# High part of the first feed-forward's items rounded by ScalarE in place of VectorE; context transfers from SyncE, denominators first

## The chip, the cores and the metric

The kernel runs on one core of a Trainium2 chip. TensorE is PE in the profile, VectorE DVE, ScalarE ACT, GpSimd POOL, SyncE SP. The metric is device microseconds of one execution.

## What is computed

Input x is 2 batches of 1024 tokens with 128 features. Two layers follow, each an attention and a feed-forward, each wrapped as "x plus the layer norm of a block applied to the layer norm of x":

```
x = x + _layernorm(_L0_attn_ref(_layernorm(x), ...))   # causal, 16 heads of 8
x = x + _layernorm(_L0_ffn_ref(_layernorm(x), ...))    # silu(x Wg^T) * (x Wu^T), times Wd^T, hidden 384
x = x + _layernorm(_L1_attn_ref(_layernorm(x), ...))   # not causal, 16 heads of 8
x = x + _layernorm(_L1_ffn_ref(_layernorm(x), ...))    # 16 experts, 4 per token, and 2 shared ones, hidden 128
```

Attention is softmax(q k / scale) v, so each head's context is a weighted sum of v divided by the sum of the weights, the denominator.

## The kernel before

There are four attention instances: 0 and 1 are the causal layer for batch 0 and 1, 2 and 3 the other layer. Each goes through 8 pairs of heads; a pair is 9 chunks of scores in the causal layer and 16 in the other. Per chunk PE makes the scores into one of two PSUM buffers, ACT takes the exponential into a ring of six tiles (`prob`), POOL masks the diagonal blocks of causal chunks, and PE multiplies with v into one PSUM bank, whose columns hold context and denominator side by side (v carries a one per head). At a pair's end that bank is emptied into `o_all`, by DVE or by ACT (`take_results`; in instance 1 always by ACT, in the step of the third chunk of the next pair). When all pairs of an instance are out, two DMAs bring the contexts of `o_all` into `ctxT`, and two the denominators into `denT`. DVE takes the reciprocal and multiplies, half of the tokens at a time (`project`), PE projects, and DVE goes on with residual and norms.

Everything that does not belong to an instance's own attention is threaded beside it: the feed-forward of batch 0 beside instance 1, that of batch 1 beside instance 2, the preparation of q, k, v of the next instance, and so on. Each engine's program is written out in its own order. PE and ACT carry a generator of side work and step it at most once per chunk, when the chunk's number has reached the number it asked for; within a chunk PE issues the scores of the chunk two ahead, the value matmuls of the chunk two behind, then its side step, and ACT the exponential, then (where it falls due) the emptying of the bank, then its side step. DVE steps its own between the pairs. Engines meet only by semaphores, and each waits in the order of its program.

A feed-forward of a batch has 6 items, 2 halves of 512 tokens by 3 thirds of the hidden width. For an item PE makes the gate and the up bank (three matmuls each, on high and low parts of a split number), ACT takes tanh of the gate (`tanh_of_gate`), DVE multiplies (1 + tanh) with the gate (semaphore `opened`) and then with the up bank (`h`). The product is split again: its high part rounded (`h_hi`, semaphore `hi`), its low part the difference (`h_lo`, `lo`), and PE adds three matmuls to the down bank. The next item's gate matmul overwrites the gate bank and so waits for `opened`, its up matmul for `h`. After three items DVE copies the down bank (`sum_out_of_bank`), PE transposes it, and DVE takes statistics. In the first feed-forward DVE makes both parts, in the second DVE the high and POOL the low part. In the last stage, the experts, ACT rounds and POOL subtracts.

SP issues most loads, among them the rows of q and k of the next instance into the tiles `qaug` and `kaug` in three groups of pairs, 13 DMAs a group (6 of k, 6 of q, one row of shifts). Group 0 goes before the stores of the context, groups 1 and 2 after them.

Of the kernel before, what the change touches and what calls it, by code (L numbers as in the profile page):

```python
# [21 lines left out]
NH2 = N // HALF  # L22
# [122 lines left out]
def build(nc, x_in, attn0_w, attn1_w, attn1_m, rows_in, consts_in, ffn_in, moe_in, router_in, pick_in, out):  # L145
    ctx = ExitStack()
    with ctx:
# [163 lines left out]
                    load_rows(eng, qaug, qpart[:, i, :], g, s)  # L311


        def store_heads(eng, i, first, target, stored):

            eng.wait_ge(sem("o_taken"), (i + 1) * PAIRS)
            if i:
                eng.wait_ge(sem("proj_ps"), NH2 * i)
            quarters = QUARTERS[CAUSAL[LAYER[i]]]
            for tile in range(NH2):  # L320
                one, two = (quarters.index((tile, block)) for block in range(2))
                eng.dma_start(target[:, :].rearrange("p (f q) -> p f q", q=QUARTER)[:, one:two + 1:two - one, :],  # L322
                              o_all[2 * VW * tile + first:2 * VW * (tile + 1):V_STEP, :, :]).then_inc(stored, 16)

        @block.sync
        def _(sp):
# [30 lines left out]
            def by_groups(i):  # L357

                sp.wait_ge(sem("k_step", i), 3)
                sp.wait_ge(sem("q_step", i), 4)  # L360
                sp.wait_ge(sem("shift_ready"), i + 1)
                load_group(i, 0)
                store_heads(sp, i - 1, 0, ctxT, sem("ctx_stored"))
                for g in range(1, len(GROUPS)):
                    load_group(i, g)

# [11 lines left out]
            sp.dma_start(pick[:, :], pick_in).then_inc(sem("pick_loaded"), 16)  # L378
            by_groups(1)

            store_heads(sp, 1, 0, ctxT, sem("ctx_stored"))
            sp.wait_ge(sem("scores_ready"), BASE[2])
            by_parts(2)
            by_groups(3)
# [7 lines left out]
            load_experts(15, EA)  # L392

            sp.wait_ge(sem("comb_ps"), NH2)
            store_heads(sp, 3, 0, ctxT, sem("ctx_stored"))
            for c in range(CHUNKS):
                store_output(c)
            sp.wait_ge(sem("out_stored"), 16 * CHUNKS)
# [3 lines left out]
        def _(pool):  # L402
# [58 lines left out]
                split_k(1)  # L461

            def beside_second():
                yield LAG + 1
                store_heads(pool, 0, 1, denT, sem("den_stored"))
                yield PREP[2] + 6
                split_k(2)

# [8 lines left out]
            split_k(0)  # L477
            masks(0, beside_first())
            masks(1, beside_second())
            store_heads(pool, 1, 1, denT, sem("den_stored"))  # L480
            for _ in range(2):
                inverse_deviation()
            for m in range(FFN_ITEMS, MOE_FIRST):
# [1 line left out]
            for _ in range(2):  # L485
                inverse_deviation()
            split_k(3)
            store_heads(pool, 2, 1, denT, sem("den_stored"))
            for _ in range(2):
                inverse_deviation()  # L490
            low_weights(0, EA)
            pool.wait_ge(sem("comb_ps"), NH2)
            store_heads(pool, 3, 1, denT, sem("den_stored"))
            for q in range(CHUNKS * EA):
                low_hidden(MOE_FIRST + q)
                if q in POWERS_AT:
# [5 lines left out]
        def _(act):  # L502
# [69 lines left out]
            def tanh_of_gate(m):  # L572
# [4 lines left out]
                    act.wait_ge(sem("h"), m - NB + 1)  # L577
                nc.scalar.activation(gate_act[:, r, :], ps[:, GATE, :], ACT.Tanh, scale=0.5).then_inc(sem("acted"), 1)

            def feed_forward(i, k):  # L580

                b = BATCH[i - 1]
                yield TURN[i][0] + 2
                high_input("ffn", b, 0, 7)
                yield TURN[i][1] + 2
                high_input("ffn", b, 1, 5)
                for j, at_slot in enumerate(GATE_SLOTS[i]):
                    yield k + at_slot + 2
                    tanh_of_gate(b * FFN_ITEMS + j)

            def router_tanh(b, bank):
                act.wait_ge(sem("router_ps"), b + 1)
# [106 lines left out]
        def _(dve):  # L699
# [188 lines left out]
            def project(i, on):  # L888

                l, b = LAYER[i], BATCH[i]  # L890
                yield 0
                dve.wait_ge(sem("ctx_stored"), 16 * STORES * (i + 1))
                dve.wait_ge(sem("den_stored"), 16 * STORES * (i + 1))
                for h in range(NH2):
                    half = slice(h * HALF, (h + 1) * HALF)
                    step(nc.vector.reciprocal(denT[:, half], denT[:, half]))
                    nc.vector.tensor_tensor(ctxT[:, half], ctxT[:, half], denT[:, half], ALU.mult).then_inc(sem("ctx_norm"), 1)
                    yield pair_at(on, PROJECT[on][h])
                for h in range(NH2):
                    dve.wait_ge(sem("proj_ps"), NH2 * i + h + 1)  # L900
                    tiles = slice(b * TB + h * TC, b * TB + (h + 1) * TC)
                    step(nc.vector.tensor_tensor(xn[:, tiles, :], ps[:, PROJ_BANKS[h], :].rearrange("p (t d) -> p t d", t=TC),
                                                 bias[l].unsqueeze(1).to_broadcast([P, TC, D]), ALU.add))
# [14 lines left out]
            def mixed_hidden(m, low=False):  # L918
# [13 lines left out]
                if m >= NB:  # L932

                    dve.wait_ge(sem("down"), m - NB + 1)
                nc.vector.tensor_copy(h_hi[:, r, :], h_32[:, r, :]).then_inc(sem("hi"), 1)
                if low:
                    dve.wait_ge(sem("hi"), m + 1)
                    nc.vector.tensor_tensor(h_lo[:, r, :], h_32[:, r, :], h_hi[:, r, :].bitcast(F32), ALU.subtract)\
                        .then_inc(sem("lo"), 1)
# [199 lines left out]
            def last_chain():  # L1139

                i = 3
                for _ in range(3):
                    yield
                dve.wait_ge(sem("ctx_stored"), 16 * STORES * (i + 1))
                dve.wait_ge(sem("den_stored"), 16 * STORES * (i + 1))
                for h in range(NH2):
                    half = slice(h * HALF, (h + 1) * HALF)
                    invert(h * HALF)
# [504 lines left out]
```

## Time and profile before

| | |
|---|---|
| median of 3 runs | 715.41 us (715.16 to 715.45) |
| the profiled execution | 716.28 us |
| its span | 714.5 us |
| mean granted clock of TensorE | 0.966 of full speed |
| instructions | 11829 |
| DMA | 25.15 MB, mean 35 GB/s |

The profile shows one execution. An engine's busy share over the whole span mixes stages with different limits. So a stretch is read by itself, and in it the timeline of an engine: start, duration, line, operation with the tiles it writes and reads, and in brackets how long the engine stood idle just before, and whose end released it. An idle time on an engine which is not waited for costs nothing. Of a matmul group the end is modelled.

### The profile page before, as it was taken

How to read it: one execution, taken by the hardware profiler on the slowest of the kernel's cores; microseconds unless marked ns; L12 is line 12 of the kernel's file. 1: busy time of each engine (PE TensorE's matmuls, PEld its weight loads, DVE VectorE, ACT ScalarE, POOL GpSimd, SP SyncE). 2: the span in 40 equal slices, each digit the busy share in tenths (PEclk: the TensorE clock that was granted, in tenths of full speed). 3: DMA queues.
4: the chain of work that ended last, by engine and by line, in shares of the span. 5: the costliest groups of instructions: out<-in, count | busy, mean ns of one | idle time of the engine just before them, and what ended most of it. 6: DMA issues, size and time to landing. Idle time of an engine off the chain costs nothing.

```text
span 714.5 us, 11829 instructions
## 1 busy us (share of the span) xinstructions
PE 621.7 (87%) x4348; PEld 281.2 (39%) x4348; DVE 385.8 (54%) x933; ACT 511.1 (72%) x634; POOL 239.2 (33%) x269
## 2 busy tenths in 40 slices
PE   3299899999994789999998989999989999699994
PEld 1123323334432113322211223211367687488882
DVE  2851521485696562452620747700199958877673
ACT  2398789896683699689899998999834554344552
POOL 5443633331134010220300003700146654266653
PEclk9689999999998799999999999999999999899997
DMA  5230011500003400000012550000100000000000
GB/s 160 69 112 2 2 45 33 163 2 1 1 3 98 134 7 1 1 1 1 0 46 71 146 177 1 1 1 1 47 13 1 1 0 1 0 16 15 2 16 15
DMA packets 18580, 25.15 MB, mean 35 GB/s; under 512 B 3352, under 2 KB 10392, under 8 KB 18520
## 3 DMA queue, kind: packets, MB, share of 16 engines
q1 hardware_dynamic: 17016, 21.07, 10.3%
q0 software_dynamic: 640, 2.10, 1.1%
q10 hardware_dynamic: 864, 1.20, 0.7%
q8 instruction: 36, 0.59, 0.3%
q14 instruction: 24, 0.20, 0.1%
HBM read 6.40 MB, written 1.05 MB: 10 GB/s over the span
## 4 chain that ended last, share of the span: by engine, by line
PE 48%; issue 19%; DVE 14%; ACT 13%; POOL 3%; DMA 1%; DVEq 0%; POOLq 0%; ACTq 0%
PE ps L1356 15%; ACT prob L620 12%; PE ps L1331 8%; PE ps L1389 4%; PE ps L1390 4%; PE ps L1391 4%; PE ps L1427 2%; PE ps L1430 2%; PE ps L1428 2%; PE ps L1434 2%; DVE h L949 2%; DVE h L916 1%; POOL h_lo L427 1%; PE ps L1284 1%; PE ps L1253 1%
## 5 line engine op out<-in xcount | busy, mean ns | idle before, releaser
L620 ACT ACTIVATE prob<-ps 128x1024 f32<-128x1024 f32 x400 | 382.1, 1032 | 47.4 <-PE ps L1331 46.4
L1356 PE MATMUL ps<-prob,v_cur 128*32 128x256 f32 (+2 forms) x2304 | 237.7, 479 | 10.6 <-issue 7.7
L1331 PE MATMUL ps<-qaug,kaug 64*128 64x512 bf16 (+3 forms) x896 | 156.9, 370 | 45.3 <-DMA qaug<-shT 20.9
L427 POOL TENSOR_TENSOR h_lo<-h,h_hi 128x512 fp32r<-128x512 f32 x78 | 103.3, 1325 | 122.9 <-ACT h_hi L643 81.9
L1331 PEld LDWEIGHTS ps<-qaug,kaug 64*128 64x128 bf16 x896 | 38.7, 93 | 228.9 <-ACT prob L620 170.6
L447 POOL TENSOR_SCALAR_AFFINE_SELECT prob<-prob 128x256 f32<-128x256 f32 x128 | 55.3, 452 | 123.7 <-ACT prob L620 122.6
L636 ACT ACTIVATE gate_act<-ps 128x512 f32<-128x512 f32 x72 | 43.3, 601 | 73.8 <-PE ps L1391 73.8
L1356 PEld LDWEIGHTS ps<-prob,v_cur 128*32 128x32 f32 x2304 | 51.6, 108 | 82.4 <-issue 67.8
L874 DVE COPY o_all<-ps 128x512 f32<-128x512 f32 x19 | 13.1, 690 | 125.2 <-PE ps L1356 125.2
L1389 PE MATMUL ps<-xT_hi,moe_hi 128*128 128x512 f32 x144 | 58.2, 404 | 5.4 <-DVE h L916 4.8
L949 DVE TENSOR_TENSOR h<-gate_act,ps 128x512 f32<-128x512 f32 x72 | 49.2, 685 | 24.1 <-PE ps L1391 20.7
L643 ACT ACTIVATE h_hi<-h 128x512 fp32r<-128x512 f32 x72 | 45.1, 626 | 23.4 <-DVE h L916 19.2
L1390 PE MATMUL ps<-xT_lo,moe_hi 128*128 128x512 f32 x144 | 57.3, 398 | 0.0
L1391 PE MATMUL ps<-xT_hi,moe_lo 128*128 128x512 f32 x144 | 57.2, 398 | 0.0
L916 DVE TENSOR_TENSOR h<-h,ps 128x512 f32<-128x512 f32 x64 | 44.0, 687 | 15.7 <-PE ps L1434 14.4
L408 POOL TENSOR_TENSOR ln<-ln,minus_half 128x8 f32<-128x8 f32 x13 | 21.4, 1647 | 73.3 <-DVE ln L721 73.1
L1389 PEld LDWEIGHTS ps<-xT_hi,moe_hi 128*128 128x128 f32 x144 | 27.6, 192 | 15.4 <-DVE h L916 4.9
L322 POOL DMA_DIRECT2D denT<-o_all x8 | 4.9, 608 | 85.5 <-issue 85.2
L1430 PE MATMUL ps<-h_lo,moe_hi 128*128 128x512 f32 x72 | 30.3, 421 | 1.6 <-POOL h_lo L427 1.4
L1391 PEld LDWEIGHTS ps<-xT_hi,moe_lo 128*128 128x128 f32 x144 | 27.5, 191 | 6.2
L1390 PEld LDWEIGHTS ps<-xT_lo,moe_hi 128*128 128x128 f32 x144 | 27.5, 191 | 6.1
L434 POOL TENSOR_TENSOR moe_lo<-moe_raw,moe_hi 128x384 fp32r<-128x384 f32 x18 | 19.3, 1105 | 28.0 <-DVE moe_hi L988 28.0
(170 smaller groups left out, 695.3 us busy)
## 6 DMA issues: line engine op xcount, KB each, us to landing
kaug<-kpart SPq DMA_DIRECT2D x48, 96.0 KB
qaug<-qpart SPq DMA_DIRECT2D x48, 96.0 KB
moe_raw<-in_moe SPq DMA_DIRECT2D x18, 192.0 KB, 3.9
ctxT<-o_all SPq DMA_DIRECT2D x8, 256.0 KB, 3.4
denT<-o_all POOLq DMA_DIRECT2D x8, 256.0 KB, 4.8
kaug<-kpart SPq DMA_DIRECT2D x24, 64.0 KB
x<-in_x SPq DMA_DIRECT2D x2, 512.0 KB, 5.8
out<-x SPq DMA_DIRECT2D x4, 256.0 KB, 2.3
```

The source lines that it names most:

```text
L427: nc.gpsimd.tensor_tensor(h_lo[:, r, :], h_32[:, r, :], h_hi[:, r, :].bitcast(F32), ALU.subtract)\
L447: nc.gpsimd.affine_select(out=blk, in_=blk, pattern=[[0, 2], [1, P]], compare_op=ALU.is_ge, fill=0.0, base=0, channel_multiplier=-1)\
L620: nc.scalar.activation(prob[:, g % RING, :, :], ps[:, 2 * (g % SB):2 * (g % SB) + 2, :], ACT.Exp, scale=SCALE[LAYER[i]]).then_inc(sem("exp ...
L643: nc.scalar.activation(h_hi[:, r, :], h_32[:, r, :], ACT.Copy).then_inc(sem("hi"), 1)
L916: nc.vector.tensor_tensor(h_32[:, r, :], h_32[:, r, :], ps[:, bank, :], ALU.mult).then_inc(sem("h"), 1)
L949: nc.vector.tensor_tensor(h_32[:, r, :], gate_act[:, r, :], ps[:, UPS[m % 2], :], ALU.mult)\
L1331: last = nc.tensor.matmul(ps[:, buf + a, col:col + count], kaug[half, p, kt * P:(kt + 1) * P], qaug[half, p, first:first + count], start=T ...
L1356: last = nc.tensor.matmul(ps[j:j + VW, O_BANK, col:col + count], v_cur[:, (PAIRS * i + p) % 3, kt, a, :], prob[:, (BASE[i] + p * n + chunk ...
L1389: nc.tensor.matmul(out, l_hi, r_hi, start=start, stop=False)
L1390: nc.tensor.matmul(out, l_hi, r_lo, start=False, stop=False)
L1391: return nc.tensor.matmul(out, l_lo, r_hi, start=False, stop=stop)
L1430: nc.tensor.matmul(ps[:, DOWN, :], w_hi, h_lo[:, r, :], start=False, stop=stop).then_inc(sem("down"), 1)
```

## The change

In the first feed-forward (instance 1, `i == 1`) the rounding of the high part moves from DVE to ACT. ACT's generator yields once after each tanh, and in that next step waits for `h` of the same item and rounds. DVE then waits for `hi` and subtracts. In the second feed-forward DVE still rounds.

The stores of the denominators move from POOL's queue to SP's, where they go just ahead of the contexts'. Before the reciprocal DVE waits only for the denominators, before the product for the contexts.

```diff
-        def store_heads(eng, i, first, target, stored):
+        def store_context(eng, i):
...
-            for tile in range(NH2):
-                one, two = (quarters.index((tile, block)) for block in range(2))
-                eng.dma_start(target[:, :].rearrange("p (f q) -> p f q", q=QUARTER)[:, one:two + 1:two - one, :],
-                              o_all[2 * VW * tile + first:2 * VW * (tile + 1):V_STEP, :, :]).then_inc(stored, 16)
+            for first, target, stored in ((1, denT, sem("den_stored")), (0, ctxT, sem("ctx_stored"))):
+                for tile in range(NH2):
+                    one, two = (quarters.index((tile, block)) for block in range(2))
+                    eng.dma_start(target[:, :].rearrange("p (f q) -> p f q", q=QUARTER)[:, one:two + 1:two - one, :],
+                                  o_all[2 * VW * tile + first:2 * VW * (tile + 1):V_STEP, :, :]).then_inc(stored, 16)
...
-                store_heads(sp, i - 1, 0, ctxT, sem("ctx_stored"))
+                store_context(sp, i - 1)
...
-                yield LAG + 1
-                store_heads(pool, 0, 1, denT, sem("den_stored"))
                 yield PREP[2] + 6
                 split_k(2)
...
+            def first_rounded(m):
+                act.wait_ge(sem("h"), m + 1)
+                if m >= NB:
+                    act.wait_ge(sem("down"), m - NB + 1)
+                nc.scalar.activation(h_hi[:, m % NB, :], h_32[:, m % NB, :], ACT.Copy).then_inc(sem("hi"), 1)
...
                     yield k + at_slot + 2
                     tanh_of_gate(b * FFN_ITEMS + j)
+                    if i == 1:
+                        yield 0
+                        first_rounded(j)
...
-                dve.wait_ge(sem("ctx_stored"), 16 * STORES * (i + 1))
                 dve.wait_ge(sem("den_stored"), 16 * STORES * (i + 1))
                 for h in range(NH2):
                     half = slice(h * HALF, (h + 1) * HALF)
                     step(nc.vector.reciprocal(denT[:, half], denT[:, half]))
+                    dve.wait_ge(sem("ctx_stored"), 16 * STORES * (i + 1))
                     nc.vector.tensor_tensor(ctxT[:, half], ctxT[:, half], denT[:, half], ALU.mult).then_inc(sem("ctx_norm"), 1)
...
-                nc.vector.tensor_copy(h_hi[:, r, :], h_32[:, r, :]).then_inc(sem("hi"), 1)
-                if low:
+                if not low:
+                    nc.vector.tensor_copy(h_hi[:, r, :], h_32[:, r, :]).then_inc(sem("hi"), 1)
+                else:
                     dve.wait_ge(sem("hi"), m + 1)
                     nc.vector.tensor_tensor(h_lo[:, r, :], h_32[:, r, :], h_hi[:, r, :].bitcast(F32), ALU.subtract)\
                         .then_inc(sem("lo"), 1)
```

ACT's order beside instance 1, from the exponential ahead of the first tanh; `prob` is an exponential, `gate_act` a tanh, `o_all` the emptying of the context bank. Before:

```order
L620 ACTIVATE prob<-ps 128x1024 x3
L578 ACTIVATE gate_act<-ps 128x512
L620 ACTIVATE prob<-ps 128x1024
L578 ACTIVATE gate_act<-ps 128x512
L620 ACTIVATE prob<-ps 128x1024 x2
L578 ACTIVATE gate_act<-ps 128x512
L620 ACTIVATE prob<-ps 128x1024
L609 ACTIVATE o_all<-ps 128x512
L620 ACTIVATE prob<-ps 128x1024
L578 ACTIVATE gate_act<-ps 128x512
```

In the changed kernel the same stretch reads:

```order
L624 ACTIVATE prob<-ps 128x1024 x3
L573 ACTIVATE gate_act<-ps 128x512
L624 ACTIVATE prob<-ps 128x1024
L579 ACTIVATE h_hi<-h_65 128x512
L624 ACTIVATE prob<-ps 128x1024
L573 ACTIVATE gate_act<-ps 128x512
L624 ACTIVATE prob<-ps 128x1024
L579 ACTIVATE h_hi<-h_65 128x512
L624 ACTIVATE prob<-ps 128x1024
L613 ACTIVATE o_all<-ps 128x512
L573 ACTIVATE gate_act<-ps 128x512
L624 ACTIVATE prob<-ps 128x1024
```

The rounding of an item takes the step after its tanh; the second tanh stands behind one exponential more, and the third tanh stands behind the emptying of the bank.

SP's order at the first handover of a context, before; `kaug` and `qaug` are the loads of groups 0 and 1:

```order
L301 DMA qaug<-qpart 16x2x1024 x6
L338 DMA qaug<-shT 2x2x1024
L322 DMA ctxT<-o_all 128x2x256
L322 DMA ctxT<-o_all 128x1x512
L301 DMA kaug<-kpart 16x3x1024 x6
L301 DMA qaug<-qpart 16x3x1024 x6
L338 DMA qaug<-shT 2x3x1024
```

And in the changed kernel:

```order
L301 DMA qaug<-qpart 16x2x1024 x6
L339 DMA qaug<-shT 2x2x1024
L323 DMA denT<-o_all 128x2x256
L323 DMA denT<-o_all 128x1x512
L323 DMA ctxT<-o_all 128x2x256
L323 DMA ctxT<-o_all 128x1x512
L301 DMA kaug<-kpart 16x3x1024 x6
L301 DMA qaug<-qpart 16x3x1024 x6
L339 DMA qaug<-shT 2x3x1024
```

The two stores of the denominators stand ahead of the contexts', and all loads behind them by two places.

## Rows read from the trace of the kernel before

**Rows 1.** Page, part 1: busy us of each engine, its share, instructions
```profile
PE 621.7 (87%) x4348; PEld 281.2 (39%) x4348; DVE 385.8 (54%) x933; ACT 511.1 (72%) x634; POOL 239.2 (33%) x269
```

**Rows 2.** Stretch 163 to 199 us: length, busy us, granted clock, DMA
```profile
163.00:199.00 36.00, 34.34 (x280) 16.11 (x282) 22.54 (x48) 24.12 (x30) 6.65 (x16) 1.00 0.01 2
```

**Rows 3.** Groups of 163 to 199 us: busy us, mean ns, idle before, releaser
```profile
L620 ACT ACTIVATE prob<-ps 128x1024 f32<-128x1024 f32 x19 | 19.1, 1036 | 6.8 <-PE ps L1331 6.8
...
L922 DVE SCALAR_TENSOR_TENSOR gate_act<-gate_act,ps 128x512 f32<-128x512 f32 x6 | 4.1, 685 | 5.5 <-ACT gate_act L578 5.5
...
L929 DVE SCALAR_TENSOR_TENSOR h<-gate_act,ps 128x512 f32<-128x512 f32 x6 | 4.1, 688 | 0.6
...
L935 DVE CAST h_hi<-h 128x512 fp32r<-128x512 f32 x6 | 3.0, 505 | 0.2
...
L938 DVE TENSOR_TENSOR h_lo<-h,h_hi 128x512 fp32r<-128x512 f32 x6 | 4.4, 732 | 0.2
```

**Rows 4.** Timeline of ACT: start, us, engine, line, operation, [idle before <-releaser]
```profile
176.19 0.60 ACT L578 ACTIVATE gate_act<-ps 128x512 f32<-128x512 f32 x1 [0.43 <-PE ps L1391]
...
179.79 0.60 ACT L609 ACTIVATE o_all<-ps 128x512 f32<-128x512 f32 x1 [1.55 <-PE ps L1356]
```

**Rows 5.** Timeline of DVE
```profile
183.79 0.69 DVE L938 TENSOR_TENSOR h_lo<-h,h_hi 128x512 fp32r<-128x512 f32 x1
184.40 0.68 DVE L956 COPY o_raw<-ps 128x512 f32<-128x512 f32 x1
```

**Rows 6.** Timeline of PE
```profile
179.68 0.50 PE L1389 MATMUL ps<-xT_hi,ffn_hi 128*128 128x512 f32 x1
...
181.27 0.39 PE L1331 MATMUL ps<-qaug,kaug 64*128 64x512 bf16 x2
...
183.05 0.39 PE L1331 MATMUL ps<-qaug,kaug 64*128 64x256 bf16 x4
...
185.13 0.66 PE L1440 MATMUL ps<-consts,o_raw 128*128 128x128 f32 x4 [0.23 <-DVE o_raw L956]
...
190.90 0.39 PE L1331 MATMUL ps<-qaug,kaug 64*128 64x384 bf16 x4
...
193.59 0.50 PE L1427 MATMUL ps<-h_hi,ffn_hi 128*128 128x512 f32 x1
```

**Rows 7.** Page, part 5: the rounding that ScalarE does in the last stage
```profile
L643 ACT ACTIVATE h_hi<-h 128x512 fp32r<-128x512 f32 x72 | 45.1, 626 | 23.4 <-DVE h L916 19.2
```

**Rows 8.** Timelines of DVE and PE, first handover of a context
```profile
130.03 3.35 DVE L896 RECIPROCAL denT<-denT 128x512 f32<-128x512 f32 x1 [8.22 <-DMA denT<-o_all]
...
143.98 0.69 DVE L902 TENSOR_TENSOR xn<-ps,rows 128x512 f32<-128x512 f32 x1 [4.75 <-PE ps L1398]
...
161.14 0.66 PE L1253 MATMUL ps<-consts,xn 128*128 128x128 f32 x4 [1.50 <-DVE xn L746]
```

**Rows 9.** Page, part 6: the stores, KB each, median us to landing
```profile
ctxT<-o_all SPq DMA_DIRECT2D x8, 256.0 KB, 3.4
denT<-o_all POOLq DMA_DIRECT2D x8, 256.0 KB, 4.8
```

**Rows 10.** Timelines of SP and PE, the loads behind the first store
```profile
121.65 1.25 SPq L322 DMA_DIRECT2D ctxT<-o_all  x2
...
132.88 0.53 SPq L338 DMA_DIRECT2D qaug<-shT  x1
...
136.46 0.10 PEld L1331 LDWEIGHTS ps<-qaug,kaug 64*128 64x128 bf16 x2 [0.41 <-issue]
```

**Rows 11.** Chain of waits: a shift row's way to its tile
```profile
232.81 1.86 DMA qaug<-shT
```

**Rows 12.** Timeline of DVE, the other three handovers
```profile
233.67 3.35 DVE L896 RECIPROCAL denT<-denT 128x512 f32<-128x512 f32 x1 [0.25 <-DMA denT<-o_all]
...
403.64 0.69 DVE L902 TENSOR_TENSOR xn<-ps,rows 128x512 f32<-128x512 f32 x1 [1.20 <-PE ps L1398]
...
521.22 1.75 DVE L1137 RECIPROCAL denT<-denT 128x256 f32<-128x256 f32 x1
```

More of the change, by code:

```diff
@@ L379, in _ @@
             by_groups(1)
-            store_heads(sp, 1, 0, ctxT, sem("ctx_stored"))
+            store_context(sp, 1)
             sp.wait_ge(sem("scores_ready"), BASE[2])
@@ L394, in _ @@
             sp.wait_ge(sem("comb_ps"), NH2)
-            store_heads(sp, 3, 0, ctxT, sem("ctx_stored"))
+            store_context(sp, 3)
             for c in range(CHUNKS):
@@ L479, in _ @@
             masks(1, beside_second())
-            store_heads(pool, 1, 1, denT, sem("den_stored"))
             for _ in range(2):
@@ L487, in _ @@
             split_k(3)
-            store_heads(pool, 2, 1, denT, sem("den_stored"))
             for _ in range(2):
@@ L491, in _ @@
             low_weights(0, EA)
-            pool.wait_ge(sem("comb_ps"), NH2)
-            store_heads(pool, 3, 1, denT, sem("den_stored"))
             for q in range(CHUNKS * EA):
@@ L1143, in last_chain @@
                     yield
+                dve.wait_ge(sem("den_stored"), 16 * STORES * (i + 1))
                 dve.wait_ge(sem("ctx_stored"), 16 * STORES * (i + 1))
-                dve.wait_ge(sem("den_stored"), 16 * STORES * (i + 1))
                 for h in range(NH2):
```

## The prediction

> **What bounds the kernel now.** The median is 715.41 us; the profiled execution took 716.28 us with a span of 714.5 us, so it lies 0.87 us above the median. The page's busy times come first: PE is busy 87% of the span and ACT 72% [rows 1]. That is a mean over stages, so the second look goes to the stretches that the change touches. The first feed-forward runs beside attention instance 1, from 163 to 199 us. There PE is busy 34.34 of 36.00 us at a granted clock of 1.00, ACT 24.12, DVE 22.54 [rows 2]: PE sets the pace, and all that a faster DVE could give back in this stretch is PE's idle time, 36.00 - 34.34 = 1.66 us. The third look is at the groups of this stretch: ACT's 19 exponentials stand idle 6.8 us in front of themselves, waiting for PE's scores, and DVE waits 5.5 us for the tanh [rows 3]. So there is room on both, but the room is in pieces, each set by the order in which the instructions stand. The fourth look is therefore at the timelines, instruction by instruction.
>
> **The rounding, moved to ScalarE.** DVE loses six casts of 505 ns, 3.0 us; ACT gains six roundings. Their price is read where ACT already does the same operation on the same shape, 626 ns [rows 3, 7]; 6 x 0.626 = 3.8 us fits by amount in the 6.8 us of idle. The order is another matter. ACT's side work moves at most one step per chunk. After a tanh, the next chunk's step is now the rounding, and so a tanh that stood one chunk after another now stands two after. The gaps of the gate slots are 1, 2, 2, 2, 2 chunks, so tanh 1 falls one chunk later (chunk 45 in place of 44) and so do all after it. Behind each tanh on DVE stand the two products, then the low part; DVE's low part now waits for ACT. Durations for the working: exponential 1.03 (the next ACT instruction starts 0.91 after it), tanh 0.60 (the next starts 0.50 after), first product 0.69, second 0.69, rounding 0.63, low part 0.69, and 0.03 to 0.10 from one engine's end to the other's start, as the timelines have it.
>
> Item 0 and 1: PE's work on them falls as before within 0.1 us, since PE asks for the gate of item 2 only 2 us after the late tanh.
>
> Item 2 is the first term. Its tanh ran at 176.19, in chunk 46. Now it comes in chunk 47, behind the emptying of the context bank, which waits for PE's value matmuls until 179.79 [rows 4]. So the tanh runs 180.29 to 180.89, the first product 180.92 to 181.61, and PE's gate matmul of item 3, which must not overwrite the bank before that, starts at 181.65 in place of 179.68 [rows 6]: 1.97 us of PE idle. The second product ends at 182.40, in time for the up matmul.
>
> The second term is the sum of the first half. PE now runs 1.97 us late: scores of chunk 49 at 183.24 (181.27 before), their exponential at 183.67, tanh 3 at 184.58, second product until 186.69, rounding 186.72 to 187.35, low part 187.38 to 188.07. On DVE the copy of the output bank stands behind that low part [rows 5]; it ends at 188.67, and PE's transposes of it, which had hardly waited at 185.13 and would stand at 187.10 with the delay alone [rows 6], start at 188.71: another 1.6 us. PE is now 3.58 us late. In between, item 4 costs PE under 0.1 us: DVE, which was late there before, is only 0.4 us later than the shift.
>
> The third term is the last item, which has no other item behind it to hide the rounding. Scores of chunk 53 at 194.48 (190.90 before), exponential at 194.92, tanh 5 at 195.83, second product until 197.94, rounding until 198.59. The down matmuls, at 193.59 before and 197.17 with the delay, start at 198.63: 1.46 us [rows 6], and their third part waits 0.22 us more for the low part. Sum: 1.97 + 0.03 + 1.58 + 1.68 = 5.26 us. Behind it nothing gives it back: DVE's chain of the norm starts from the last down matmul, PE's chunks follow at the pace of ACT, and the third and fourth instances wait for both.
>
> Bounds of each. First term: with the shortest hops 1.6, with a slower start of the tanh 2.3. Second: nothing, if the low part is done before PE asks; 2.6, if one more exponential comes between. Third: nothing to 2.3 in the same way. I take the middle ones, since the steps are single instructions with their own rows.
>
> A rule weighed here. By the rows the rounding costs 626 ns on ACT against 505 on DVE [rows 3, 7]. The Trainium skill (ScalarE: Activation LUTs, Rules for kernel authors) says to give simple arithmetic to VectorE and keep ScalarE for functions. By that rule alone the loss would be the difference of the durations, 6 x 0.121 = 0.7 us, which gives 716.1; by the rows of the order it is 5.26.
>
> **The stores, moved from POOL to SyncE.** Eight DMAs leave POOL's queue and stand in SP's ahead of the context's, four pairs in all. The denominators' stores took 4.8 us to land, the contexts' 3.4 [rows 9]. At the first handover DVE sat 8.22 us until the denominators came at 130.03; issued by SP at 121.65 they land near 125.1, 4.9 us sooner. But this goes nowhere: after the reciprocals DVE waits again, 4.75 us, for the second projection [rows 8], which PE does at chunk 20 of its own order. The wait only grows by the same 4.9 us. At the second handover DVE had waited 0.25 us, since its own preparation kept it until then; at the third it waits 1.20 us for the projection after the reciprocals; in the last it took up the reciprocal without any wait [rows 12]. Four times nothing. PE's wait of 1.50 us for the normalised input [rows 8] hangs on that second projection and stays.
>
> What SP's queue pays: one more pair of issues, 1.25 us together as the context's pair took [rows 10], stands ahead of the twenty-six loads of groups 1 and 2. The last load of group 1 was issued at 132.88; at 134.13 now, with 1.86 us on its way [rows 11], it lands at 135.99. PE first needs the group at 136.46 [rows 10]. The cover is 0.47 us; gone, the price is up to 1.25. At the other handovers SP stands idle behind the stores, or PE needs the group many chunks later. On POOL the masks, powers and low parts behind the four stores can only start sooner; in the rows above nobody waits for them. I take 0 for the whole part, from -1.50 (PE's wait, if the chain did start sooner) to +1.25.
>
> **Sum.** +5.26 on the profiled execution: span 719.8, time 721.5. On the median: 715.41 + 5.26 = 720.7 us, 0.7% slower.
>
> **Rivals.** Hidden: ACT's 3.8 us go into its 6.8 us of idle and PE meets its data in time; 715.4. For it speaks the amount of idle time [rows 3], against it that the order puts tanh 2 behind the emptied bank, with PE's matmul right after the same value matmuls.
>
> Relief, the one on the other side: DVE without six casts gives its low part and its norm chain sooner, and the denominators' 4.9 us reach PE. Place: PE's idle of 1.66 us in the stretch and 1.50 us at 161.14 [rows 2, 8]; all of it gone, 715.41 - 3.16 = 712.2. It decides only if tanh 2 ends by 178.9, so that its product ends before 179.68. The Trainium skill (Perfetto Trace Analysis, Optimizing Scalar/DVE Operations) says that work may go to Scalar where DVE is saturated. By that rule this rival would not hold here, as DVE is busy 22.54 of 36.00 us [rows 2].
>
> Late loads: as forecast, and group 1 comes 1.25 us late at chunk 18, where PE and ACT stand: 720.7 + 1.25 = 721.9. For it speaks a cover of only 0.47 us; against it that the bytes on the way are the same as before.
>
> **How the numbers follow.** Forecast 0.70, late loads 0.11, hidden 0.11, relief 0.08. A measurement tells 0.2%, 1.4 us, from no change. Slower by more than that: forecast and late loads, and a little off for a forecast whose terms shrink, 0.82. Within: hidden, less a part that strays, 0.10. Faster: relief, 0.08. The range leaves out the hidden case and the relief, 0.19, and takes the bounds of the rest: low, the first term at 1.6 with the others nearly gone, 716.8; high, all upper ends together would be 2.3 + 2.6 + 2.3 + 1.25 = 8.45; that all of them come at once is little likely, so it stops at 7.8, 723.2.
>
> **What would show it.** In the changed profile: in ACT's timeline the tanh of item 2 right behind the copy of the context bank; a PE gap near 2 us before a gate matmul, released by DVE's product; one near 1.6 us before the transposes of the first sum; one near 1.5 us before the last down matmul, released by ACT's rounding; the stretch, 36 us long before, near 41, with PE busy the same 34.3 us in it. DVE's wait for the denominators falls from 8.22 to about 3.3 us, and its wait for the second projection grows. The step on the stores is wrong if PE waits for a load near 136 us, or if its 1.50 us at 161 are gone. The prediction is wrong if the gap before the gate matmul of item 3 is not there, or if the second handover or the last stage differs in length by over 1 us.

## The result, and the profile after

The changed kernel takes 721.78 us in the median (721.72 to 722.47), the kernel before 715.28 us in the same session; the ratio is 1.0094, with a 95% interval of 1.0082 to 1.0107. So it is slower by 6.5 us, where 5.26 were forecast. The profiled execution took 722.47 us. The page's first part, span and busy us of each engine [rows 1]:

```profile
span 720.7 us, 11837 instructions
...
PE 622.6 (86%) x4348; PEld 280.9 (39%) x4348; DVE 382.8 (53%) x927; ACT 514.2 (71%) x640; POOL 233.4 (32%) x261
```

Busy times hardly move: PE has 0.9 us more, ACT 3.1, DVE 3.0 less. The loss must be waiting, or slower work in one place. To find the place, marks that both traces have are set beside each other. Ahead of the changed place the two traces already lie up to about 0.7 us apart, so lengths between marks are compared, not times of day. One stage holds all: from PE's transposes at 161.14 us before and 160.46 after [rows 8] to ACT's first copy into `xnT`, at 216.87 and 223.39. It grew from 55.73 to 62.93 us, by 7.20. In the profiled executions the work ahead of it was 0.69 us shorter and what follows 0.32, which is why the spans differ by 6.2 only. The marks, first the end of the stage before the change, then its start and end after it:

```profile
216.87 1.08 ACT L505 ACTIVATE xnT<-ps 128x512 f32<-128x512 f32 x2
```

```profile
160.46 0.66 PE L1258 MATMUL ps<-consts,xn 128*128 128x128 f32 x4 [1.50 <-DVE xn L750]
...
223.39 1.08 ACT L500 ACTIVATE xnT<-ps 128x512 f32<-128x512 f32 x2
```

This length, "the stage" from here on, resolves the experiments better than the time of a whole execution.

The stretch of [rows 2] in the changed kernel (length, busy us of PE, PEld, DVE, ACT, POOL, granted clock, DMA share, GB/s), between the same marks:

```profile
162.31:205.51 43.20, 36.47 (x280) 16.38 (x282) 19.27 (x42) 27.44 (x36) 6.25 (x16) 0.96 0.00 1
```

It is 43.20 us long and not 36.00. Of the 7.20 us, PE's idle time takes 5.07 (6.73 against 1.66), close to the 5.26 of the forecast. But PE is also busy 2.13 us longer, with the same count of rows, x280, at a mean clock of 0.96. That was not forecast.

PE's timeline shows where (start, us, engine, line, operation, and in brackets the idle time before and what ended it):

```profile
181.14 0.50 PE L1394 MATMUL ps<-xT_hi,ffn_hi 128*128 128x512 f32 x1 [1.91 <-DVE gate_act L926]
...
188.41 0.66 PE L1445 MATMUL ps<-consts,o_raw 128*128 128x128 f32 x4 [1.89 <-DVE o_raw L961]
...
191.08 0.80 PE L1432 MATMUL ps<-h_hi,ffn_hi 128*128 128x512 f32 x1
191.67 0.63 PE L1433 MATMUL ps<-h_hi,ffn_lo 128*128 128x512 f32 x1
...
196.48 0.50 PE L1432 MATMUL ps<-h_hi,ffn_hi 128*128 128x512 f32 x1
196.82 0.40 PE L1433 MATMUL ps<-h_hi,ffn_lo 128*128 128x512 f32 x1
...
199.76 0.50 PE L1432 MATMUL ps<-h_hi,ffn_hi 128*128 128x512 f32 x1 [1.41 <-ACT h_hi L579]
```

Three gaps stand where none, or 0.23 us, stood before [rows 6]: ahead of the gate matmul of item 3, ahead of the transposes of the first sum, ahead of the last down matmuls. And behind the second gap the first two down matmuls of an item start 0.59 us apart, which at 196.48 start 0.34 apart. The windows of 1 us, with the granted clock behind the busy times:

```profile
188.00:189.00 1.00, 0.59 (x5) 0.59 (x6) 0.35 (x1) 0.00 (x0) 0.00 (x0) 1.00 0.00 0
189.00:190.00 1.00, 1.00 (x6) 0.38 (x4) 0.75 (x2) 0.00 (x0) 0.00 (x0) 0.95 0.00 0
190.00:191.00 1.00, 1.00 (x10) 0.20 (x8) 0.97 (x6) 0.82 (x1) 0.00 (x0) 0.50 0.00 0
...
193.00:194.00 1.00, 1.00 (x14) 0.41 (x12) 0.26 (x1) 0.69 (x1) 0.00 (x0) 0.85 0.00 0
```

The granted clock falls to 0.50, 1.2 GHz in place of 2.4, from just before 190 until a little after 193 us. Between the marks on either side PE loses 1.41 us by it. In order the delay grows by 2.15 us up to the end of the first gap, by 1.82 more up to the end of the second, 1.41 in the stretch at half clock, 1.48 at the third gap and 0.35 behind it: 7.21. Of the 2.13 us by which PE is busy longer, 1.41 are thus the half clock; the other 0.72 lie at the gaps.

ACT's timeline has the cause that was forecast for the first gap, the emptying of the bank and the tanh of item 2 right behind it, and at the end the rounding of item 5 [rows 4]:

```profile
179.28 0.60 ACT L613 ACTIVATE o_all<-ps 128x512 f32<-128x512 f32 x1 [1.57 <-PE ps L1361]
179.77 0.59 ACT L573 ACTIVATE gate_act<-ps 128x512 f32<-128x512 f32 x1
...
196.03 1.02 ACT L624 ACTIVATE prob<-ps 128x1024 f32<-128x1024 f32 x1 [1.17 <-PE ps L1336]
196.95 0.59 ACT L573 ACTIVATE gate_act<-ps 128x512 f32<-128x512 f32 x1
...
199.07 0.63 ACT L579 ACTIVATE h_hi<-h 128x512 fp32r<-128x512 f32 x1 [0.22 <-DVE h L933]
```

DVE's timeline at the handover of the first context [rows 8], and at the first sum [rows 5]:

```profile
125.32 3.35 DVE L899 RECIPROCAL denT<-denT 128x512 f32<-128x512 f32 x1 [4.19 <-DMA denT<-o_all]
...
131.00 0.30 DVE L865 COPY v_cur<-v_all 128x128 f32<-128x128 f32 x1 [1.60 <-ACT o_all L613]
...
137.86 0.69 DVE L906 TENSOR_TENSOR xn<-ps,rows 128x512 f32<-128x512 f32 x1 [2.64 <-PE ps L1403]
...
143.29 0.69 DVE L906 TENSOR_TENSOR xn<-ps,rows 128x512 f32<-128x512 f32 x1 [4.74 <-PE ps L1403]
...
187.06 0.69 DVE L943 TENSOR_TENSOR h_lo<-h,h_hi 128x512 fp32r<-128x512 f32 x1 [0.79 <-ACT h_hi L579]
187.67 0.68 DVE L961 COPY o_raw<-ps 128x512 f32<-128x512 f32 x1
```

The denominators come earlier, the wait falls from 8.22 to 4.19 us, and DVE waits the time away again further on.

### The profile page after: what moved, and what is told of

Same layout as the page of the kernel before. It is cut to its first block, busy times and chain, and to the rows that moved or that the text cites. A ratio compares the mean times of both kernels' runs of the same rounds, so it can differ in the third digit from the quotient of the medians.

```text
span 720.7 us, 11837 instructions
## 1 busy us (share of the span) xinstructions
PE 622.6 (86%) x4348; PEld 280.9 (39%) x4348; DVE 382.8 (53%) x927; ACT 514.2 (71%) x640; POOL 233.4 (32%) x261
## 3 DMA queue, kind: packets, MB, share of 16 engines
HBM read 6.40 MB, written 1.05 MB: 10 GB/s over the span
## 4 chain that ended last, share of the span: by engine, by line
PE 47%; issue 20%; DVE 14%; ACT 13%; POOL 4%; DMA 1%; DVEq 0%; POOLq 0%; ACTq 0%
PE ps L1361 14%; ACT prob L624 12%; PE ps L1336 8%; PE ps L1394 5%; PE ps L1396 4%; PE ps L1395 4%; PE ps L1432 2%; PE ps L1435 2%; PE ps L1433 2%; PE ps L1439 2%; DVE h L954 2%; DVE h L920 1%; POOL h_lo L428 1%; PE ps L1258 1%; DVE denT L1142 1%
## 5 line engine op out<-in xcount | busy, mean ns | idle before, releaser
L1432 PE MATMUL ps<-h_hi,moe_hi 128*128 128x512 f32 x72 | 28.4, 394 | 0.1
```

## The experiments

The theory after the result, called the order theory: the loss is the order in which ScalarE's side work stands, in three places, and TensorE's stretch at half clock is a fourth loss that the gaps bring with them. Rivals: the stores take part in it; it is the amount of work that ScalarE gains; the half clock has another cause. The changed kernel and the twelve experiments in one table (time in the median; ratio to the kernel before in the same session, with its interval; the stage of the one profiled execution, against 55.73 us before; PE's gaps in us ahead of the gate matmul, the transposes and the last down matmuls; the gap behind which the granted clock falls in the stage of that execution):

| kernel | us | ratio | stage | gaps | half clock |
|---|---|---|---|---|---|
| changed | 721.78 | 1.0094 [1.0082, 1.0107] | 62.93 | 1.91, 1.89, 1.41 | second |
| stores_only | 715.14 | 0.9998 [0.9988, 1.0009] | 55.71 | as before | none |
| tanh_first | 720.10 | 1.0064 [1.0050, 1.0078] | 60.94 | -, 1.83, 1.42 | second |
| sum_first | 721.86 | 1.0080 [1.0063, 1.0096] | 62.47 | 1.91, -, 1.41 | first and third |
| gap_filled | 721.60 | 1.0092 [1.0077, 1.0107] | 61.47 | 1.91, filled, 1.40 | none |
| last_on_dve | 722.05 | 1.0097 [1.0081, 1.0112] | 62.69 | 1.91, 1.91, 1.30 | second |
| round_only | 722.07 | 1.0098 [1.0083, 1.0114] | 62.72 | 1.91, 1.77, 1.40 | first |
| both_first | 717.50 | 1.0035 [1.0022, 1.0047] | 58.05 | -, 0.47, 1.40 | none |
| three_undone | 718.00 | 1.0035 [1.0022, 1.0049] | 57.85 | -, 0.47, 1.30 | none |
| slip_only | 721.50 | 1.0082 [1.0068, 1.0096] | 62.65 | 1.91, 1.78, 1.30 | second |
| no_slip | 717.10 | 1.0027 [1.0016, 1.0038] | 57.08 | -, 1.05, - | none |
| no_slip_sum_first | 715.20 | 0.9998 [0.9989, 1.0008] | 55.84 | -, -, - | none |
| all_filled | 720.27 | 1.0076 [1.0062, 1.0090] | 61.52 | all filled | none |

A dash is a gap under 0.4 us.

### One part at a time: stores_only and round_only

stores_only keeps the stores as changed, with the rounding back on VectorE:

```
-                    if i == 1:
-                        yield 0
-                        first_rounded(j)
...
-                if not low:
-                    nc.vector.tensor_copy(h_hi[:, r, :], h_32[:, r, :]).then_inc(sem("hi"), 1)
-                else:
+                nc.vector.tensor_copy(h_hi[:, r, :], h_32[:, r, :]).then_inc(sem("hi"), 1)
+                if low:
```

> The stores as in the changed kernel, the rounding on DVE as before. Theory 'order' (the whole loss comes from waits that the place of the rounding in ACT's order makes): 715.3 us, no change beyond 0.7; DVE's wait for the denominators at the first handover falls from 8.2 to about 4.2 us and reappears as waits for PE's projections. Rival 'stores': part of the 6.5 us is theirs, so this kernel takes over 716.5; or they give something back, under 714.5.

round_only is the other half: the kernel before, with `first_rounded` and the lines that call it, and the stores of the denominators still on POOL.

> The kernel before, with the rounding of the six items on ScalarE alone; the stores of denominators and contexts stay in their queues. Order theory: the whole of the loss comes from the rounding, so about 721.8 us, and the stage from the first transposes to the copies of the normalised first half is about 63 us long as in the changed kernel. Rival: rounding and stores work on each other, the stores alone being free only because nothing else was late: then it is nearer to 715 to 719 and the stage is under 61 us. In either case VectorE waits about 8 us for the denominators at the first handover, as before the change.

Measured: the stores alone change nothing, 0.9998 and a stage 0.02 us shorter. The rounding alone takes 722.07 us and has all three gaps. The stores are out. In round_only the half clock follows the first gap and not the second:

```profile
179.89 0.61 PE L1399 MATMUL ps<-xT_hi,ffn_hi 128*128 128x512 f32 x1 [1.91 <-DVE gate_act L931]
```

```profile
179.00:180.00 1.00, 0.11 (x1) 0.11 (x2) 0.74 (x2) 1.00 (x2) 0.00 (x0) 1.00 0.00 0
180.00:181.00 1.00, 1.00 (x3) 0.80 (x4) 0.63 (x1) 0.37 (x2) 0.77 (x2) 0.56 0.00 0
```

The second fence is of its 1-us windows, columns as above: 0.11 us of work in the first window, and in the next the clock is down. Which gap brings the fall differs between kernels with the same gaps.

### One place put right: tanh_first and sum_first

tanh_first makes ScalarE's step of side work at chunk 47 stand ahead of the emptying of the bank:

```
+                    side_first = i == 1 and k == 47
+                    if side_first and turn is not None and k >= turn:
+                        turn = next(side, None)
                     if k >= n and k % n == 2 and k // n - 1 in TAKEN_BY_ACT[i]:
                         take_results(i, k // n - 1)
-                    if turn is not None and k >= turn:
+                    if not side_first and turn is not None and k >= turn:
                         turn = next(side, None)
```

> The changed kernel, but in chunk 47 of instance 1 ACT does its side step (the tanh of item 2) ahead of emptying the context bank. 'Order': PE's gap of 1.91 us before the gate matmuls of item 3 goes, the other gaps stay: 719.6 us; 718.2 if the half clock that follows the second gap goes with it. Rival 'amount' (3.8 us of roundings are more than ACT can take in this stretch, whatever stands where): the wait turns up elsewhere, 721.8.

sum_first puts VectorE's copy of the first sum ahead of the low part of item 3, that is, ahead of its wait for the rounding (`between` is that copy for item 3, and the copy is left out where it stood):

```
                 else:
+                    if between is not None:
+                        between()
                     dve.wait_ge(sem("hi"), m + 1)
...
-                    mixed_hidden(b * FFN_ITEMS + j, low=i == 1)
+                    first_sum = (lambda: sum_out_of_bank(2 * b)) if i == 1 and j == 3 else None
+                    mixed_hidden(b * FFN_ITEMS + j, low=i == 1, between=first_sum)
                     if j == 3:
-                        sum_out_of_bank(2 * b)
+                        if i != 1:
+                            sum_out_of_bank(2 * b)
```

> The changed kernel, but DVE copies the first sum out of its bank ahead of the low part of item 3, so that the copy no longer stands behind ACT's rounding. 'Order': PE's gap of 1.89 us before the transposes shrinks to about 0.5, 720.4 us; and if the half clock from 190 to 193 us hangs on that gap, its 1.4 us go too, 719.0. 'Amount': 721.8.

Measured: with the tanh first, the gap before the gate matmul is gone and the stage is 1.99 us shorter; the first term is that order. ACT's tanh of item 2 and PE's gate matmul of item 3 in tanh_first:

```profile
178.19 0.59 ACT L573 ACTIVATE gate_act<-ps 128x512 f32<-128x512 f32 x1
```

```profile
179.74 0.50 PE L1397 MATMUL ps<-xT_hi,ffn_hi 128*128 128x512 f32 x1
```

With the sum first, the gap before the transposes is gone too, but the stage is only 0.46 us shorter. The windows tell why (length, busy us, granted clock):

```profile
181.00:185.00 4.00, 4.00 (x17) 1.70 (x17) 1.57 (x3) 1.75 (x4) 0.77 (x2) 0.59 0.02 4
185.00:198.00 13.00, 11.56 (x84) 5.64 (x85) 8.39 (x19) 8.40 (x12) 2.35 (x6) 0.99 0.00 0
198.00:202.00 4.00, 3.90 (x23) 0.82 (x22) 1.19 (x2) 1.76 (x2) 0.00 (x0) 0.60 0.00 0
```

The clock fell twice in place of once, behind the first gap and behind the third. What the order gave, the clock took. From the median alone, 721.86, the second term would have been called wrong. The single executions fit this: four, the profiled one among them, took 721.75 to 721.99 us at a mean granted clock of 0.962 to 0.963, and two took 719.20 and 719.54 us at 0.967, near the 719.0 that was expected without the half clock.

### TensorE kept at work: gap_filled and all_filled

Both add matmuls of 512 columns into banks that are free at that time; their results are not used. gap_filled has seven in the second gap, all_filled five, seven and five in the three gaps. The edit for the second:

```
+                    if i == 1 and j == FH + 1:
+                        pe.wait_ge(sem("h"), m)
+                        for _ in range(7):
+                            nc.tensor.matmul(ps[:, UP, :], ffn_hi[:, 1, 0:P], xT[0][0][:, 0:HALF], start=True, stop=True)
```

> The changed kernel with seven more matmuls of 512 columns in PE's second gap, before the transposes; they write the up bank, which is overwritten after. They cover about 1.6 of the 1.89 us. If the fall of the clock to one half after that gap comes from PE's idle time there, the matmuls of chunks 51 and 52 run at the full clock again: 720.4 us. If the fall has another cause: 721.8, or up to 0.3 more.

> The changed kernel with extra matmuls of 512 columns in all three gaps (5, 7 and 5 of them, into banks that are free then), so that TensorE has something to do while it waits. Clock theory (about 1.4 us of the loss is TensorE's stretch at half clock, which follows a gap): the granted clock is 1.00 in the whole stage, the stage is about 61.5 us long in place of 62.9, and the median is about 1.4 us under the changed kernel's, 720.3. Rival: the half clock has nothing to do with the gaps, or happens in some executions only and in these too; a stretch at half clock is still there, or the median stays at 721.8.

Measured: with one gap filled, the profiled execution has no fall and its stage is 1.46 us shorter, but the median, 721.60, shows nothing of it. Why is not shown. In other executions a fall may have come behind one of the two open gaps, as it did in round_only and sum_first; but the profiled execution, whose stage has no fall, itself took 721.56 us. Against the changed kernel's profiled execution, 722.47 us, it won 1.46 us in the stage and lost 0.66 ahead of it, where no edit stands. With all three filled the stage is 1.41 us shorter than in the changed kernel, 61.52, and the median 1.5 us, 720.27, as the clock theory had it. The median alone would not carry this: one of its five executions took 721.80, and its ratio's interval overlaps the changed kernel's. In all_filled's timeline of PE:

```profile
178.41 1.42 PE L1472 MATMUL ps<-xT_hi,ffn_hi 128*128 128x512 f32 x5 [0.70 <-ACT o_all L613]
...
184.84 1.86 PE L1479 MATMUL ps<-xT_hi,ffn_hi 128*128 128x512 f32 x7
186.90 0.66 PE L1445 MATMUL ps<-consts,o_raw 128*128 128x128 f32 x4 [0.21 <-DVE o_raw L961]
...
195.39 1.42 PE L1494 MATMUL ps<-xT_hi,ffn_hi 128*128 128x512 f32 x5
```

```profile
178.00:202.00 24.00, 23.22 (x161) 11.53 (x161) 13.01 (x29) 14.17 (x19) 3.12 (x8) 1.00 0.00 1
```

The second fence is its window over the three places: the clock is 1.00 throughout. So by the two profiled executions the stage's 7.20 us are 1.41 of clock and 5.79 of order, as the marks had it. The kernel is still slower than before by 0.8%, as the extra matmuls only pass the time until the data come.

### All places put right: last_on_dve, both_first, three_undone

The third gap ends with ScalarE's rounding of item 5, so last_on_dve gives that one back to VectorE:

```
-                    if i == 1:
+                    if i == 1 and j < FFN_ITEMS - 1:
                         yield 0
                         first_rounded(j)
...
-                if not low:
+                if not low or m == FFN_ITEMS - 1:
                     nc.vector.tensor_copy(h_hi[:, r, :], h_32[:, r, :]).then_inc(sem("hi"), 1)
-                else:
+                if low:
```

both_first has the edits of tanh_first and sum_first, and three_undone all three.

> The changed kernel, but the last of the six items is rounded by VectorE as before. Order theory: the gap of 1.41 us before the last down matmuls, which ScalarE's rounding of that item releases, goes, and with it the longer third part, together about 1.8 us: 720.0 us; the gaps of about 1.9 us before the gate matmul of item 3 and before the transposes of the first sum stay. Rival, amount theory (the loss is ScalarE's added work, 0.63 us an item): one rounding less, 0.6 us, 721.2. Rival, clock theory (the whole of what lies above the two gaps is the stretch at half clock): 721.8 and the last gap's place taken by something else.

> The changed kernel with the tanh of item 2 ahead of the emptying of the bank and the copy of the first sum ahead of the low part of item 3; ScalarE still rounds all six items. Order theory: only the third gap of about 1.4 us and the longer third part are left, 1.8 us: 717.0 if the clock stays whole, 718.5 if it falls to half behind the one gap that is left. Amount theory: the full loss, 721.8.

> The changed kernel with all three places put right at once: the tanh of item 2 ahead of the emptying of the bank, the copy of the first sum ahead of the low part of item 3, the last item rounded by VectorE. ScalarE still rounds five of six items. Order theory, with the half clock as a consequence of the gaps: no gap over 1 us is left in the stage, the clock stays whole, and the time is that of the kernel before within 1 us, 714.5 to 716. Amount theory: five roundings by ScalarE still cost five sixths of the loss, about 720.5. Clock theory (half clock comes with the rounding whatever the gaps): 716.5 to 718, with a stretch at half clock.

Measured: both_first came out as the order theory had it, 717.50 for 717.0. The other two did not. last_on_dve took 722.05 for 720.0, three_undone 718.00 for 714.5 to 716. PE's timeline of last_on_dve at the third gap:

```profile
199.29 0.50 PE L1432 MATMUL ps<-h_hi,ffn_hi 128*128 128x512 f32 x1 [1.30 <-DVE h_hi L940]
```

The gap is 1.30 us in place of 1.41, and now VectorE's own cast ends it. Who rounds is worth 0.11 us there. DVE's timeline shows what is really late:

```profile
197.21 0.69 DVE L926 SCALAR_TENSOR_TENSOR gate_act<-gate_act,ps 128x512 f32<-128x512 f32 x1 [1.90 <-ACT gate_act L573]
```

The first product waits 1.90 us for the tanh. In the kernel before it had waited 0.22 us, as its tanh came ahead of the next chunk's exponential; DVE's and ACT's rows of before:

```profile
190.95 0.69 DVE L922 SCALAR_TENSOR_TENSOR gate_act<-gate_act,ps 128x512 f32<-128x512 f32 x1 [0.22 <-ACT gate_act L578]
```

```profile
190.31 0.60 ACT L578 ACTIVATE gate_act<-ps 128x512 f32<-128x512 f32 x1 [0.65 <-PE ps L1391]
191.34 1.03 ACT L620 ACTIVATE prob<-ps 128x1024 f32<-128x1024 f32 x1 [0.42 <-PE ps L1331]
```

In the changed kernel it stands behind that exponential, as the rows of ACT at 196.03 and 196.95 above show. So the theory fell for the third place, and a better one was formed, the slip theory: all three gaps come from one thing, that the step added between the tanhs of items 0 and 1, which had been one chunk apart, sets back the tanhs of items 1 to 5 by one chunk. The later tanhs are two chunks apart, so a rounding would fit between them; but nothing makes up the one chunk again. The rival is that VectorE's wait for the rounding makes the second and third gap.

### The slip alone, and the rounding without it

slip_only takes the rounding from ScalarE and leaves the empty step:

```
                     tanh_of_gate(b * FFN_ITEMS + j)
                     if i == 1:
                         yield 0
-                        first_rounded(j)
```

with VectorE's lines as in stores_only. no_slip keeps the six roundings on ScalarE and lets the first one share the step of the tanh of item 1:

```
                     tanh_of_gate(b * FFN_ITEMS + j)
                     if i == 1:
-                        yield 0
-                        first_rounded(j)
+                        if j == 1:
+                            first_rounded(0)
+                        if j:
+                            yield 0
+                            first_rounded(j)
```

no_slip_sum_first has the edit of sum_first as well.

> The stores as changed, all roundings on VectorE as before; ScalarE gets no rounding, only an empty step behind each tanh, so that the tanhs of items 1 to 5 stand one chunk later, as in the changed kernel. Slip theory (the loss is the place of the tanhs, set back by one chunk, and not the rounding): the three gaps come back almost whole, about 1.9 us before the gate matmul of item 3, 1.5 us before the transposes of the first sum, 1.3 us before the last down matmuls, and the time is 720 to 721.5. Rival, rounding theory (VectorE's wait for ScalarE's rounding makes the second and the third gap): only the first gap comes back, 717.4, or 718.8 with half clock behind it. If neither counts, 715.1.

> The changed kernel, all six roundings on ScalarE, but the rounding of item 0 stands in the same step as the tanh of item 1, right behind it, so that no tanh is set back; each later rounding stands one chunk behind its tanh, as there are two chunks between the tanhs. Slip theory: the gap before the gate matmul of item 3 and the one before the last down matmuls go; before the transposes of the first sum up to 0.9 us is left, since the low part of item 3 still waits for ScalarE's rounding; 715.2 to 716.2. Rounding theory: the second and the third gap stay, 1.9 and 1.4 us, 718.5 to 720. Amount theory: 721.8.

> As the run without the slip, and the copy of the first sum stands on VectorE ahead of the low part of item 3. Slip theory: no gap over 0.5 us is left in the stage and the clock stays whole; 714.8 to 715.6, no different from the kernel before. Rounding theory: the third gap stays, 1.4 us, 716.5 to 718. Amount theory: 721.8.

Measured: slip_only, in which ScalarE rounds nothing, takes 721.50 us; its stage grew by 6.92 of the 7.20 us, a fall of the clock behind the second gap included. As no work was added to ScalarE, the amount theory is out too. PE's timeline of slip_only:

```profile
180.91 0.50 PE L1392 MATMUL ps<-xT_hi,ffn_hi 128*128 128x512 f32 x1 [1.91 <-DVE gate_act L925]
...
188.06 0.66 PE L1443 MATMUL ps<-consts,o_raw 128*128 128x128 f32 x4 [1.78 <-DVE o_raw L959]
...
199.33 0.50 PE L1430 MATMUL ps<-h_hi,ffn_hi 128*128 128x512 f32 x1 [1.30 <-DVE h_hi L938]
```

The three gaps are all there, 0.00, 0.11 and 0.11 us shorter than in the changed kernel. And no_slip, with all six roundings on ScalarE, has lost the first and the third. ACT's timeline of no_slip, around the emptying of the bank:

```profile
175.65 0.59 ACT L573 ACTIVATE gate_act<-ps 128x512 f32<-128x512 f32 x1
176.17 1.02 ACT L627 ACTIVATE prob<-ps 128x1024 f32<-128x1024 f32 x1
178.75 0.60 ACT L616 ACTIVATE o_all<-ps 128x512 f32<-128x512 f32 x1 [1.56 <-PE ps L1364]
179.25 0.62 ACT L579 ACTIVATE h_hi<-h 128x512 fp32r<-128x512 f32 x1
```

The tanh of item 2 is back in chunk 46, and the rounding stands behind the emptied bank in its place, where PE loses no time by it. One gap is left, 1.05 us before the transposes, a little over the 0.9 that was expected:

```profile
184.91 0.66 PE L1448 MATMUL ps<-consts,o_raw 128*128 128x128 f32 x4 [1.05 <-DVE o_raw L964]
```

That is what the rounding itself costs, with a stage 1.35 us longer and 717.10 us; it was expected up to 716.2. Of the 1.35 us, 0.82 stand at this gap and 0.51 at the last down matmuls. With the copy of the sum ahead of the low part, no gap is left: 715.20 us, a stage of 55.84, a ratio of 0.9998. PE's transposes and last down matmuls in no_slip_sum_first:

```profile
183.99 0.60 PE L1452 MATMUL ps<-consts,o_raw 128*128 128x128 f32 x4
...
192.53 0.50 PE L1439 MATMUL ps<-h_hi,ffn_hi 128*128 128x512 f32 x1
```

But this is a balance of two parts. Counted from the start of the stage, PE is 0.39 us earlier than in the kernel before behind the transposes, whose copy no longer waits for the low part, and it loses 0.50 us at the last down matmuls. So the moved copy pays for the rounding; what it would give the kernel before by itself was not tried. VectorE's time, 3.0 us less, gives nothing that shows. No version was shown to be faster than the kernel before.

## Why the prediction was right, and where not

- **The time.** 720.7 was forecast and 721.78 measured, inside the range. (The range's low end does not follow from its own terms: 715.41 and 1.6 are 717.0, not 716.8.) The order terms were 5.26 and came to 5.80: 2.15 for 2.00, 1.82 for 1.58, 1.83 for 1.68.
- **First term.** Right in place, cause and size: the tanh right behind the emptying of the bank, 1.91 us of gap for 1.97, released by the product; tanh_first takes it out.
- **Second and third term.** Right in place and near in size, but the cause that the prediction put in front, the wait for ScalarE's rounding, was the small part: 0.11 us of each gap. The working held all the same because its tanh times, 184.58 and 195.83, already carried the chunk by which all tanhs fall back. The sentence "the last item has no other item behind it to hide the rounding" names the wrong thing: with VectorE's cast there, 1.30 of 1.41 us stay. Only where the slip is gone does the rounding show a price of its own, in no_slip, 1.05 us of gap before the transposes.
- **The step that failed: the clock.** The prediction took PE busy for the same 34.3 us at a granted clock of 1.00 and the stretch for 41 us; it was 36.47 us, at 0.96, and 43.20. The missing term is 1.41 us, TensorE at half clock behind a gap. It makes up the larger part of the difference between 5.26 and the stage's 7.20; the order terms, 0.54 short, make up the rest. The sum took the gaps for idle time only. The Trainium skill (TensorE: Matmul & The Clock Gate, A second HAM failure mode: psum-queue depth-cycling) tells of a kernel in which frequent short idle times between groups of matmuls made the clock swing between its two levels; the trace agrees, 0.50 at 190 to 193 us behind two gaps of 1.9 us.
- **The stores.** Nothing, as forecast, in stores_only. Two details differ. The wait for the denominators fell to 4.19 us and not to 3.3. And the time did not go to the second projection alone, where the wait stayed at 4.74 us: 1.60 went to the emptying of a bank by ScalarE and 2.64 to the first projection, of which before there was next to nothing. PE's 1.50 us behind it stayed, as said. The loads of group 1 met PE; no wait for a load stands there.
- **Rivals.** Late loads and relief did not happen. Hidden failed for this kernel. Its argument, 3.8 us of work into 6.8 us of idle, comes nearer once the slip is gone, but not for nothing: no_slip pays 1.35 us in the stage, and no_slip_sum_first is level only with the copy moved too. The estimate of 0.7 us from the difference of the durations, 716.1, met neither the changed kernel nor these two: no_slip lost 1.65 us in the median, no_slip_sum_first nothing. The order sets the price.

## To carry to other kernels

Where side work advances one step at a time beside a main loop, price a new step by what it does to all steps behind it: here an empty step, with the fall of the clock that followed, cost 6.9 us of the stage's 7.2, and the work in it the other 0.3; without the slip the same work cost 1.35 us. When a forecast puts gaps of two microseconds into a busy TensorE, look at the granted clock behind them too, as a gap can cost more than its length. And when an engine's wait is named as the cause, undo that wait alone: the last releaser of a gap is not always what made it.

## What the runs showed of the hardware

In the stage the granted clock fell to 0.50 behind gaps of 1.4 to 1.9 us in six of the seven kernels whose profile has two or three of these gaps open; in gap_filled, with two open, it did not. Behind a single one of 1.05 to 1.40 us (no_slip, both_first, three_undone) it did not fall either, nor with all gaps filled or gone. Which gap it follows is not the same from kernel to kernel: the first in round_only, the second in the changed kernel, the first and the third in sum_first. A fall lasted 3 to 4 us and cost about 1.4.

Only one execution of each kernel has a profile, and one place shows what that leaves open. Near 87 us, ahead of everything that the edits change, PE stands idle for 1.75 to 1.78 us in all fourteen profiles, the only gap over 0.6 us from 45 to 95 us. Behind it the clock fell in seven profiles, the kernel before and the changed one among them, and stayed whole in the other seven. PE's gap and a window behind it, in the kernel before and then in stores_only:

```profile
87.13 0.86 PE L1356 MATMUL ps<-prob,v_cur 128*32 128x128 f32 x12 [1.77 <-POOL prob L447]
90.00:91.00 1.00, 1.00 (x10) 0.21 (x10) 0.97 (x2) 0.47 (x2) 0.77 (x2) 0.50 0.00 0
```

```profile
87.58 0.86 PE L1357 MATMUL ps<-prob,v_cur 128*32 128x128 f32 x12 [1.76 <-POOL prob L448]
90.00:91.00 1.00, 1.00 (x12) 0.25 (x10) 1.00 (x2) 1.00 (x2) 0.54 (x2) 1.00 0.00 0
```

The copy of the next bank then waits 2.83 to 3.03 us on VectorE where the clock fell, and 1.57 us where it did not. So a single gap can bring a fall too, and the same gap does so in one execution and not in another: a forecast can carry the fall as a term with a chance, and a difference of about 1.4 us between single executions need not come from the edit. What decides whether the clock falls, and behind which gap, was not tried.
